# Cross-attention scores, values and projection as plain fp32 matmuls in place of three passes over rounded halves

### What is the reference?

```python
text = _layernorm(x)                                   # 4 x 256 x 256
q = (text @ Wq)   # 16 heads of 128
k, v = ctx @ Wk, ctx @ Wv                              # 8 heads of 128, each used by two query heads
scores = einsum('bhtd,bhsd->bhts', q, k) / sqrt(128)
attn = nan_to_num(softmax(where(mask, scores, -inf)))
out = einsum('bhts,bhsd->bhtd', attn, v) @ Wo
x = x + tanh(g_xattn[1]) * out
```

### What was edited?

Scores, values and projection become one plain fp32 matmul each where there were three fp32r passes. Their operands (`cT`, `cS`, `qT`, `pT`, `oT`, `nvo`) are no longer split: ScalarE copies them whole, in fp32, and VectorE's subtractions for them fall away, with their semaphores. The product that makes the queries keeps its three passes, and so `mqk` and the normalised rows `xnT3` stay split. Buffers, order of the heads and all other work stay.

```diff
-        nvo = [sb(f"nvo{k}", [P, NH, H], F32R) for k in range(2)]
+        nvo_both = sb("nvo_both", [P, 2, NH, H])
+        nvo = nvo_both[:, 0]
...
-        cT = [sb(f"cT{k}", [P, L], F32R) for k in range(2)]
-        cS = [sb(f"cS{k}", [P, 2, DM], F32R) for k in range(2)]
-        qT = [sb(f"qT{k}", [P, 2, L], F32R) for k in range(2)]
+        cT = sb("cT", [P, L])
+        cS = sb("cS", [P, 2, DM])
+        qT = sb("qT", [P, 2, L])
...
-        pT = [sb(f"pT{k}", [P, 2, 2, L], F32R) for k in range(2)]
-        oT = [sb(f"oT{k}", [P, 2, L], F32R) for k in range(2)]
+        pT = sb("pT", [P, 2, 2, L])
+        oT = sb("oT", [P, 2, L])
...
-            def q_high(b, h):
+            def turned_q(b, h):
                 i = NH * b + h
                 act.wait_ge(q_done, i + 1)
                 wait_count(act, s_done, i - 1)
-                A(qT[0][:, h % 2], bank(0)[:, 0:L], ACT.Copy).then_inc(q_hi, 1)
+                A(qT[:, h % 2], bank(0)[:, 0:L], ACT.Copy).then_inc(q_ready, 1)
...
-                A(pT[0][:, h % 2].rearrange("p a b -> p (a b)"), bank(3 + h % 2), ACT.Copy).then_inc(pT_hi, 1)
+                A(pT[:, h % 2].rearrange("p a b -> p (a b)"), bank(3 + h % 2), ACT.Copy).then_inc(pT_ready, 1)
...
-                A(oT[0][:, h % 2], bank(5)[:, 0:L], ACT.Copy).then_inc(o_hi, 1)
+                A(oT[:, h % 2], bank(5)[:, 0:L], ACT.Copy).then_inc(o_ready, 1)
...
                 for tt in range(2):
-                    last = mm3(ps[:, 1 + h % 2, L * tt:L * tt + L],
-                               [q[:, h % 2, P * tt:P * tt + P] for q in qT], [v[:] for v in cT], True, True)
+                    last = pe.matmul(ps[:, 1 + h % 2, L * tt:L * tt + L], qT[:, h % 2, P * tt:P * tt + P], cT[:],
+                                     start=True, stop=True)
...
                 for st in range(2):
-                    last = mm3(ps[:, 5, 0:L], [v[:, st, :] for v in cS], [v[:, h % 2, st, :] for v in pT],
-                               st == 0, st == 1)
+                    last = pe.matmul(ps[:, 5, 0:L], cS[:, st, :], pT[:, h % 2, st, :], start=(st == 0),
+                                     stop=(st == 1))
...
                 for tt in range(2):
-                    last = mm3(ps[:, 6 + tt, 0:H], [v[:, h % 2, P * tt:P * tt + P] for v in oT],
-                               [n[:, h % NH, :] for n in nvo], h % NH == 0, h % NH == NH - 1)
+                    last = pe.matmul(ps[:, 6 + tt, 0:H], oT[:, h % 2, P * tt:P * tt + P], nvo[:, h % NH, :],
+                                     start=(h % NH == 0), stop=(h % NH == NH - 1))
...
-            def q_low(b, h):
-                i = NH * b + h
-                dve.wait_ge(q_hi, i + 1)
-                wait_count(dve, s_done, i - 1)
-                low(qT[1][:, h % 2], bank(0)[:, 0:L], qT[0][:, h % 2], q_ready)
...
-            def pT_low(b, h):
-                i = NH * b + h
-                dve.wait_ge(pT_hi, i + 1)
-                wait_count(dve, av_done, i - 1)
-                low(pT[1][:, h % 2].rearrange("p a b -> p (a b)"), bank(3 + h % 2),
-                    pT[0][:, h % 2].rearrange("p a b -> p (a b)"), pT_ready)
-
-            def o_low(b, h):
-                i = NH * b + h
-                dve.wait_ge(o_hi, i + 1)
-                wait_count(dve, o_added, i - 1)
-                low(oT[1][:, h % 2], bank(5)[:, 0:L], oT[0][:, h % 2], o_ready)
```

More of the change, by code:

```diff
@@ L295, in build_program @@
                                                         sem("xnT3_ready"))
-        c_hi, c_ready = sem("c_hi"), sem("c_ready")
+        c_ready, rows_ready = sem("c_ready"), sem("rows_ready")
         idx_here, x2_kept = sem("idx_here"), sem("x2_kept")
-        q_done, q_hi, q_ready = sem("q_done"), sem("q_hi"), sem("q_ready")
+        q_done, q_ready = sem("q_done"), sem("q_ready")
         s_done, s_masked, p_exp, p_inv, p_ready = (sem("s_done"), sem("s_masked"), sem("p_exp"), sem("p_inv"),
                                                    sem("p_ready"))
-        pT_in_psum, pT_hi, pT_ready = sem("pT_in_psum"), sem("pT_hi"), sem("pT_ready")
-        av_done, o_hi, o_ready, o_added = sem("av_done"), sem("o_hi"), sem("o_ready"), sem("o_added")
+        pT_in_psum, pT_ready = sem("pT_in_psum"), sem("pT_ready")
+        av_done, o_ready, o_added = sem("av_done"), sem("o_ready"), sem("o_added")
         x3_ready = sem("x3_ready")
@@ L516, in _ @@
                 pool.wait_ge(d_eo[k], 16 * (NPAIR // 4))
-            pool.wait_ge(mn_ready, 2 * NKV)
+            pool.wait_ge(mn_ready, NKV)
+            pool.wait_ge(mn_hi, 2 * NKV)
             def gather(b, cc, k):
@@ L684, in _ @@
                     turned_wq(g + 1)
-                for k, dst in enumerate((mqk, nvo)):
+                for k, dst in enumerate((mqk[0], nvo)):
                     act.wait_ge(mn_done, 2 * g + k + 1)
-                    A(dst[0][:, 2 * g:2 * g + 2].rearrange("p a b c -> p (a b c)" if k == 0 else "p a b -> p (a b)"),
+                    A(dst[:, 2 * g:2 * g + 2].rearrange("p a b c -> p (a b c)" if k == 0 else "p a b -> p (a b)"),
                       bank(6 - 4 * (g % 2) + k), ACT.Copy).then_inc(mn_hi, 1)
@@ L734, in context_high @@
                 wait_count(act, s_done, NH * b)
-                A(cT[0][:], ctxT[:, bass.ds(b, 1), PAD:].rearrange("p a l -> p (a l)"), ACT.Copy).then_inc(c_hi, 1)
+                A(cT[:], ctxT[:, bass.ds(b, 1), PAD:].rearrange("p a l -> p (a l)"), ACT.Copy).then_inc(c_ready, 1)
             def context_rows_high(b):
                 wait_count(act, av_done, NH * b)
-                A(cS[0][:], ctx_tm[:, bass.ds(2 * b, 2), :], ACT.Copy).then_inc(c_hi, 1)
+                A(cS[:], ctx_tm[:, bass.ds(2 * b, 2), :], ACT.Copy).then_inc(rows_ready, 1)
             def norm_high(b):
@@ L762, in exps, with turned_p @@
                 last.then_inc(p_exp, 1)
-            def pT_high(b, h):
+            def turned_p(b, h):
                 i = NH * b + h
@@ L767, in pT_high, with turned_o @@
                 wait_count(act, av_done, i - 1)
-                A(pT[0][:, h % 2].rearrange("p a b -> p (a b)"), bank(3 + h % 2), ACT.Copy).then_inc(pT_hi, 1)
-            def o_high(b, h):
+                A(pT[:, h % 2].rearrange("p a b -> p (a b)"), bank(3 + h % 2), ACT.Copy).then_inc(pT_ready, 1)
+            def turned_o(b, h):
                 i = NH * b + h
@@ L791, in attend @@
                     if not (first and h < 2) and h < NH + 2:
-                        pT_high(b, h - 2)
+                        turned_p(b, h - 2)
                     if h == NH - 1 and not last:
@@ L795, in attend @@
                     if not (first and h < 3):
-                        o_high(b, h - 3)
+                        turned_o(b, h - 3)
                     if not (last and h + 2 >= NH):
-                        q_high(b, h + 2)
+                        turned_q(b, h + 2)
                     if h < NH:
@@ L811, in _ @@
             keep_x2(0)
-            q_high(0, 0)
-            q_high(0, 1)
+            turned_q(0, 0)
+            turned_q(0, 1)
             attend(0, True, False)
@@ L1007, in _ @@
                 if g > 1:
-                    pe.wait_ge(mn_ready, 2 * g - 3)
+                    pe.wait_ge(mn_ready, g - 1)
                 for hh in range(2):
@@ L1014, in _ @@
                 if g > 1:
-                    pe.wait_ge(mn_ready, 2 * g - 2)
+                    pe.wait_ge(mn_hi, 2 * g - 2)
                 for hh in range(2):
@@ L1075, in expert_turn @@
                         down(8 * r + j - 2, (j - 2) % 8)
-            pe.wait_ge(mn_ready, 2 * NKV)
+            pe.wait_ge(mn_ready, NKV)
+            pe.wait_ge(mn_hi, 2 * NKV)
             turn_rows(0, 0)
@@ L1135, in scores @@
                 if h == 0:
-                    pe.wait_ge(c_ready, 2 * b + 1)
+                    pe.wait_ge(c_ready, b + 1)
                 wait_count(pe, s_masked, i - 1)
                 for tt in range(2):
-                    last = mm3(ps[:, 1 + h % 2, L * tt:L * tt + L],
-                               [q[:, h % 2, P * tt:P * tt + P] for q in qT], [v[:] for v in cT], True, True)
+                    last = pe.matmul(ps[:, 1 + h % 2, L * tt:L * tt + L], qT[:, h % 2, P * tt:P * tt + P], cT[:],
+                                     start=True, stop=True)
                 last.then_inc(s_done, 1)
@@ L1156, in values @@
                 if h == 0:
-                    pe.wait_ge(c_ready, 2 * b + 2)
+                    pe.wait_ge(rows_ready, b + 1)
                 wait_count(pe, o_ready, i)
                 for st in range(2):
-                    last = mm3(ps[:, 5, 0:L], [v[:, st, :] for v in cS], [v[:, h % 2, st, :] for v in pT],
-                               st == 0, st == 1)
+                    last = pe.matmul(ps[:, 5, 0:L], cS[:, st, :], pT[:, h % 2, st, :], start=(st == 0),
+                                     stop=(st == 1))
                 last.then_inc(av_done, 1)
@@ L1449, in _ @@
             for g in range(NKV):
[L1450 to L1455, removed]
```

(12 more changed lines are left out.)

### What does the profiler show before the change?

The page is one execution under the profiler, slowest core; times in us unless marked ns, Lnnn a source line. Parts: engine busy times, 40 slices in busy tenths (PEclk is TensorE's granted clock), DMA queues, the critical chain, the costliest instruction groups (busy, mean ns, idle before and its releaser), DMA issues.

```text
span 755.4 us, 11410 instructions
## 1 busy us (share of the span) xinstructions
PE 506.7 (67%) x3001; PEld 355.4 (47%) x3004; DVE 515.9 (68%) x1377; ACT 359.8 (48%) x815; POOL 317.5 (42%) x326
## 2 busy tenths in 40 slices
PE   6826774277734709799513798998998999433322
PEld 3302223022234605444313798998998999321112
DVE  4289994899956502212664798898898888788764
ACT  2466540255302604322231666666666667665663
POOL 4028740297547751211482853863763333110100
PEclk9957996599955959856855999999999999855655
DMA  7919000010011227998123210230320000000000
GB/s 235 326 39 319 0 0 0 8 42 35 29 49 58 56 89 205 307 288 248 66 84 112 71 43 2 66 48 1 56 55 0 2 2 2 0 6 8 14 14 15
DMA packets 46350, 56.64 MB, mean 75 GB/s; under 512 B 7010, under 2 KB 40503, under 8 KB 45540
## 3 DMA queue, kind: packets, MB, share of 16 engines
q1 hardware_dynamic: 38628, 39.34, 17.3%
q0 software_dynamic: 7680, 16.80, 8.2%
HBM read 42.48 MB, written 17.83 MB: 80 GB/s over the span
## 4 chain that ended last, share of the span: by engine, by line
issue 40%; POOL 18%; PE 16%; DVE 14%; ACT 5%; DMA 3%; another core or an unknown queue 2%; DVEq 1%; SPq 1%; POOLq 1%; ACTq 0%
POOL G L525 6%; POOL expert_in L465 5%; DVE hot L1334 4%; POOL pn L541 4%; PE ps L1044 4%; PE ps L1063 3%; PE ps L873 2%; PE ps L1026 2%; DMA ebuf<-expert_in 1%; DVE hc L1343 1%; PE ps L1055 1%; DVE G L1500 1%; PE ps L923 1%; POOL frt L549 1%
## 5 line engine op out<-in xcount | busy, mean ns | idle before, releaser
L541 POOL TENSOR_TENSOR pn<-pr,pinv 128x512 f32<-128x512 f32 x64 | 66.9, 1045 | 95.8 <-DVE pinv L1586 95.2
L923 PE MATMUL ps<-hc,ident 128*128 128x512 f32 x128 | 74.0, 667 | 29.1 <-DVE hc L1343 28.9
L460 POOL TENSOR_TENSOR dbu<-du,brow 128x512 f32<-128x512 f32 x56 | 70.5, 1271 | 43.0 <-ACT brow L646 27.6
L1334 DVE TENSOR_TENSOR_SCAN hot<-ps,dbu 128x512 f32<-128x512 f32 x64 | 77.4, 1212 | 3.9 <-ACT ps L635 3.9
L525 POOL DMA_INDIRECT G<-expert_out,idx_b x64 | 70.9, 1108 | 17.5 <-issue 17.5
L465 POOL DMA_INDIRECT expert_in<-xn,idx_s x64 | 64.2, 1004 | 17.2 <-issue 16.9
L760 ACT ACTIVATE pr<-ebuf,smin 128x256 f32<-128x256 f32 x128 | 63.7, 500 | 11.9 <-DVE smin L1575 11.6
L635 ACT ACTIVATE ps<-dtv,amat 128x510 f32<-128x510 f32 x64 | 44.0, 689 | 44.2 <-DVE hot L1334 44.2
L1461 DVE TENSOR_TENSOR hg<-sg,ps 128x96 f32<-128x96 f32 x32 | 8.1, 254 | 71.9 <-ACT sg L700 59.1
L923 PEld LDWEIGHTS ps<-hc,ident 128*128 128x128 f32 x128 | 20.1, 195 | 72.0 <-DVE hc L1343 71.4
L1575 DVE CUSTOM_DVE_ANT_0 ebuf<-ps,mb 128x256 f32<-128x256 f32 x128 | 48.9, 420 | 0.4 <-issue 0.4
(11 more groups left out here) (277 smaller groups left out, 1583.9 us busy)
## 6 DMA issues: line engine op xcount, KB each, us to landing
wgu<-in_L_ffn_wg SPq DMA_DIRECT2D x15, 384.0 KB, 6.4
wgu<-in_L_ffn_wu SPq DMA_DIRECT2D x15, 384.0 KB, 7.3
wdn<-in_L_ffn_wd SPq DMA_DIRECT2D x15, 384.0 KB, 8.4
expert_in<-zeros SPq DMA_DIRECT2D x4, 1024.0 KB
ebuf<-expert_in SPq DMA_DIRECT2D x32, 128.0 KB, 5.4
expert_out<-xn POOLq DMA_DIRECT2D x32, 128.0 KB, 5.0
wq<-in_L_xattn_Wq SPq DMA_DIRECT2D x1, 2048.0 KB, 9.0
wo<-in_L_xattn_Wo SPq DMA_DIRECT2D x1, 2048.0 KB, 14.6
```

The costliest lines, as they stand in the source:

```text
L460: nc.gpsimd.tensor_tensor(dbu[:, j, :], du[:, j % 2, 512 * hb:512 * hb + 512], brow[:, j // 2, :], ALU.mult).then_inc(pool_dbu, 1)
L541: nc.gpsimd.tensor_tensor(pn[:, h % 2], pr[:, h % 2], pinv[:, h % 2, :].unsqueeze(2).to_broadcast([P, 2, L]), ALU.mult)\
L923: pe.matmul(bank(2 + j % 2), ident[:], hc[:, j % 2, :], start=(first and j < 2), stop=(last_turn and j > 1)).then_inc(y_added, 1)
L1334: V.tensor_tensor_scan(hst[:, j, :], bank(j % 2), dbu[:, j, :], 0.0, ALU.mult, ALU.add)\
```

### How long did it take before?

| | us |
|---|---|
| measured, median of 3 runs | 786.27 |
| measured, the three runs | 780.47, 786.27, 786.5 |
| the profiled execution, first to last instruction (its span) | 755.4 |
| TensorE busy (matmul) | 506.7 (67%) |
| VectorE busy | 515.9 (68%) |
| ScalarE busy | 359.8 (48%) |
| GpSimd busy | 317.5 (42%) |

### What was expected?

TensorE was taken to bound attention: 64 heads x 3.77 = 241 us plus 3 us of remaining idle, 244 against 222, so +22 us and 786 becomes 808 us. Range 801 to 814; slower 0.92.

### Did it help?

The edit cost 1.2% of the run time.

| | median us | runs |
|---|---|---|
| before | 781.91 | 11 (778.2 to 790.86) |
| after | 790.92 | 11 (784.31 to 796.73) |

The ratio is 1.0125, with a 95% interval from 1.0099 to 1.0151: the change costs 9 us by the medians and 10 us by the ratio. That is clear of the noise, and less than 2%. It was forecast to cost 22 us, with 801 us as the lower end of the range.

What follows compares the result with a forecast made beforehand.

Steps and rivals of the forecast that it cites:

- TensorE bounds the full-rate heads: Attention stage: TensorE busy 208.6 of 222 us, matmuls back to back every 0.12 us, one head at full rate 3.30 us.
- The price of a plain fp32 product, taken from the preparation of the weights: 128x256 product in plain fp32: 0.43 us each in the preparation, against 0.355 to 0.36 us for three reduced passes.
- The period of 3.77 us: Attention, per head: six products in plain fp32 add 0.45 to 0.48 us to 3.30; 64 heads make 241 us.
- The waits before: Attention: 222 us for 64 heads is 11 us over 64 x 3.30; a slower TensorE hides 7 to 8 us of it.
- What idle stays, 3 us: Attention: 3 us of TensorE idle remain after the change, added to 241 us to give 244 against 222.
- VectorE's relief "helps only where TensorE waits": Attention: about 1.5 us less VectorE work per head helps only in first heads and heads sharing time with gathers and expert sums.
- The other way out, faster through a shorter round trip over VectorE: Attention: VectorE's round trip holds the period, fp32 products overlap tighter; 3.2 us per head, kernel about 770 us; faster 0.04.
- Nothing outside the stage changes: Rest of the kernel, outside attention: no part changes by more than 1 us.

### Why the forecast had the direction and missed the size

The forecast was 22 us slower, 808 us; measured were 9 us, 791 us. The main cause of the measured outcome: TensorE has 0.43 us more to do per head, about 27 us over the stage, and some 18 of these fell into gaps in which it had waited for GpSimd and VectorE. The table tells it for each kernel. The stage reaches from the first to the last scaling of probabilities. Its work is an estimate: a full head has 28 matmul records with three passes and 22 with plain fp32, so the number of records in the stage says how many full heads' work it holds, and that is multiplied by the time of a head at full rate.

| TensorE | VectorE | stage us | work: full heads x us | waits: the difference |
|---|---|---|---|---|
| three passes | low halves (before) | 224.4 | 1732 / 28 = 61.9; x 3.30 = 204.1 | 20.3 |
| three passes | none | 212.4 | 1730 / 28 = 61.8; x 3.30 = 203.9 | 8.5 |
| plain fp32 | low halves | 238.2 | 1360 / 22 = 61.8; x 3.73 = 230.6 | 7.6 |
| plain fp32 | none (after) | 233.4 | 1360 / 22 = 61.8; x 3.73 = 230.6 | 2.8 |

- **TensorE bounds the full-rate heads: right.** They went from 3.30 to 3.73 us, with the matmuls back to back in both kernels and the clock granted at 1.00.
- **The price of a plain fp32 product, taken from the preparation of the weights: right.** It is 0.43 us in attention too, against 0.36 us for three reduced passes.
- **The period of 3.77 us: a little too long.** The forecast took 0.47 us more per head, where its own two prices give 0.45, and 0.43 was measured. It also counted 64 heads of it, 30 us in all, where the stage holds 61.8 and the work grew by 26.5. That is 3.6 us.
- **The waits before: the step that failed.** The forecast took a window of 222 us, set 64 full heads against it and so found 11 us above the full rate, of which it let 8 be covered. The window cut both ends of the stage off: it holds 1718 records, the work of 61.4 heads or 202.5 us, so 19.5 us of it were waits. From the first to the last scaling it was 20.3 us, and 17.5 of these were covered instead of 8. Nor are these waits scattered pauses. Eight turns in each of the first three batches took 3.6 us on average, since GpSimd gathers twice and scales once in nearly all of them: in the second batch eight turns took 28.88 us before and 29.41 after. The last six turns of that batch, in which VectorE sums and normalises the next batch's rows, took 22.90 us before and 23.29 after. There a slower TensorE costs nearly nothing.
- **What idle stays, 3 us: right.** The estimate above leaves 2.8 us. In the profile TensorE is idle for 2.9 of 233.4 us, in the first three heads of the first batch, where it waits for scaled probabilities. With the work (3.6 us too much) and the waits before (9.3 too few), the forecast of 22 us comes down to the 9 measured.
- **VectorE's relief "helps only where TensorE waits": right, and worth more than thought with three passes.** Removed alone, with the three passes kept, the low halves gave 12.6 us by the ratio (765.7 us in a set with 780.2 before) and 12.0 us of the stage. With plain fp32 products and the low halves still computed the kernel took 795.0 us, in the same set in which the changed kernel took 787.9: there the relief is worth 7 us of time, 4.8 us of the stage; the 2 us between them are within the spread of four runs. So the change is not a sum of two terms: 13.8 us is what TensorE's price alone adds to the stage, 12.0 what the relief alone takes off, which would leave 1.8 us, and 9.0 were found: both halves fill the same waits.
- **The other way out, faster through a shorter round trip over VectorE: it didn't happen, but its half is real.** The last six turns of a batch did wait for VectorE: relieved of the low halves, with three passes kept, they took 20.9 us instead of 22.9, and the whole kernel became faster (ratio 0.984). The plain fp32 products more than spend that, for full-rate heads went from 3.30 to 3.73 us, not to the 3.2 that this way needed.
- **Nothing outside the stage changes: nothing speaks against it.** The preparation of the attention weights took 50 us in the first profile of the changed kernel and 17 us in the first of the kernel before; the kernel before, profiled again, took 50 us too. From the last projection to the end the six profiles take 104.4 to 105.6 us. Between the first expert product and the first scores two profiles of the changed kernel differ by 5 us (133.4 and 128.1), so that a change of 1 us there could not be seen.

That GpSimd's gathers held their heads at 3.6 us is read from its timeline with three passes, one scaling (1.05 us) and two gathers (1.04 and 1.00) without a wait on another engine, and from their staying at 3.6 us when VectorE was relieved; a kernel with fewer gathers wasn't tried.

### What carries over to other kernels?

Before pricing a slower instruction, split the stage by landmarks (one instruction that runs once per turn) and write down the time of each turn: only turns that run at the engine's own full rate pay the whole price, the others pay what exceeds their present pace. Count the work in the window from its records and not from the number of turns in the program, or the waits come out too small. Here 27 us of added work cost 9. And if work is moved between engines, price the two halves both alone and together, since the gaps that one of them opens are those that the other fills.

### What did the runs show of the hardware?

- Plain fp32, 128x128 weights by 128x256: 0.43 us start to start at full clock, also right behind reduced passes; the reduced pass 0.12 us. The first product after a change between the two kinds shows a longer record (0.47 us for a reduced pass behind fp32 ones, 0.28 otherwise).
- One profile can be far from its kernel's median. In five of six profiles the preparation, while GpSimd scatters rows by indirect DMA, stood still for long: ScalarE's timeline in the changed kernel shows waits of 5.7 to 10.6 us for a signal that the profile can't assign, though TensorE had issued the products of the first two groups of heads by 251 us. In the remaining one there was no such wait, though GpSimd scattered in the same rhythm, and it was 27 us shorter than the second profile of the same kernel.

```profile
259.03 0.60 ACT L689 ACTIVATE mqk<-ps 128x512 fp32r<-128x512 f32 x1 [5.72 <-remote]
266.04 0.60 ACT L689 ACTIVATE nvo_both<-ps 128x512 f32<-128x512 f32 x1 [6.41 <-remote]
273.04 0.60 ACT L681 ACTIVATE wqT<-ps 128x512 f32<-128x512 f32 x1 [6.41 <-remote]
284.26 0.60 ACT L689 ACTIVATE mqk<-ps 128x512 fp32r<-128x512 f32 x1 [10.62 <-remote]
```

Why it stands still is open. Both kernels show it, so the comparison of their attention stages doesn't rest on it.
